# Window attention of the third layer on 32x64 and 64x64 array tiles, with the rotation on VectorE alone

## The diff under test

In the scores, each head's 32 channels are contracted on their own on a 32x64 array tile, one for each of four heads and two windows, so k needs no zeros and one plain copy brings q and k out of PSUM. P is stored without its zero halves: the 64 keys of a head of group 0 and of the same head of group 1 share the 128 columns, and four transposes take the place of eight. The values run on 64x64 array tiles, and v is laid out for them by four copies. The scores buffer in PSUM and that of the transposed P go from two buffers to one. The two products of the rotation that GpSimd did move to VectorE, two memsets go, and all slots are written out.

```diff
@@ buffers
-        vx = sb("vx", [P, RING, HEADS, VW], F32)
-        qT = sb("qT", [P, 2, G, P], F32)
-        kT = sb("kT", [P, 2, G, HG, P], F32)
-        pb = sb("pb", [P, 2, HEADS, P], F32)
-        pT = sb("pT", [P, 2, HEADS, P], F32)
+        vx = sb("vx", [P, RING, 2, HG, VW], F32)
+        qkT = sb("qkT", [P, 2, 2 * G, P], F32)
+        pb = sb("pb", [P, 2, HG, G * WT], F32)
+        pT = sb("pT", [P, 2, HG, P], F32)
-        psS = ctx.enter_context(nc.psum_tensor("psS", [P, 2, NT], F32))
-        psP = ctx.enter_context(nc.psum_tensor("psP", [P, 2, 2, NT], F32))
-        psO = ctx.enter_context(nc.psum_tensor("psO", [P, NT], F32))
+        psS = ctx.enter_context(nc.psum_tensor("psS", [P, HG, NT], F32))
+        psP = ctx.enter_context(nc.psum_tensor("psP", [P, NT], F32))
+        psO = ctx.enter_context(nc.psum_tensor("psO", [P, G, NT], F32))
@@ slots
-            for s in range(SLOT0):
-                body(fixed(s))
-            with engine.Fori(0, (SLOT1 - SLOT0) // RING) as r:
-                for b in range(RING):
-                    body(lambda k: (r * RING + (SLOT0 + b - k), (SLOT0 + b - k) % RING, r + (SLOT0 + b - k) // RING))
-            for s in range(SLOT1, PAIRS + LAG):
+            for s in range(PAIRS + LAG):
                 body(fixed(s))
@@ GpSimd
-            nc.gpsimd.memset(pb[:, :, :, :].rearrange("p b h n -> p (b h n)"), 0.0).then_inc(zeroed, 1)
-            nc.gpsimd.memset(kT[:, :, :, :, :].rearrange("p b g h n -> p (b g h n)"), 0.0).then_inc(zeroed, 1)
-            nc.gpsimd.memset(vx[:, :, :, HD:VW].rearrange("p b h o -> p (b h o)"), 1.0).then_inc(zeroed, 1)
-            pool.wait_ge(tab_in, 16)
+            nc.gpsimd.memset(vx[:, :, :, :, HD:VW].rearrange("p b w h o -> p (b w h o)"), 1.0).then_inc(zeroed, 1)
-            def rotate(i):
...
-                nc.gpsimd.tensor_tensor(o[:, :, 0], x[:, :, 1], s[:, :, 0], ALU.mult).then_inc(t2_done, 1)
-                nc.gpsimd.tensor_tensor(o[:, :, 1], x[:, :, 0], s[:, :, 1], ALU.mult).then_inc(t2_done, 1)
@@ VectorE, rope1
+                x = qkv[:, b, 0:2 * C].rearrange("p (n two) -> p n two", two=2)
+                s = tab[:, 1, :].rearrange("p (n two) -> p n two", two=2)
+                o = t2[:, b % 2, :].rearrange("p (n two) -> p n two", two=2)
+                if again(i, 2):
+                    dve.wait_ge(r_ready, i - 1)
+                nc.vector.tensor_tensor(o[:, :, 0], x[:, :, 1], s[:, :, 0], ALU.mult).then_inc(t2_done, 1)
+                nc.vector.tensor_tensor(o[:, :, 1], x[:, :, 0], s[:, :, 1], ALU.mult).then_inc(t2_done, 1)
@@ ScalarE
-                nc.scalar.activation(qT[:, b % 2, :, :], A[:, 0:G, :], ACT.Copy)
-                for h in range(HG):
-                    on = slice(h * HD, (h + 1) * HD)
-                    last = nc.scalar.activation(kT[on, b % 2, :, h, :], A[on, G:2 * G, :], ACT.Copy)
-                last.then_inc(a_ready, 1)
+                nc.scalar.activation(qkT[:, b % 2, :, :].rearrange("p s n -> p (s n)"), psA[:, :], ACT.Copy).then_inc(a_ready, 1)
-                nc.scalar.activation(vx[:, b, :, 0:HD], qkv[:, b, 2 * C:3 * C].rearrange("p (h d) -> p h d", d=HD), ACT.Copy).then_inc(vx_ready, 1)
+                for g in range(G):
+                    for w in range(2):
+                        on, to = slice(w * WT, (w + 1) * WT), slice(g * WT, (g + 1) * WT)
+                        last = nc.scalar.activation(vx[to, b, w, :, 0:HD], qkv[on, b, 2 * C + g * P:2 * C + (g + 1) * P].rearrange("p (h d) -> p h d", d=HD),
+                                                    ACT.Copy)
+                last.then_inc(vx_ready, 1)
-                for w in range(2):
-                    on = slice(w * WT, (w + 1) * WT)
-                    last = nc.scalar.activation(pb[on, b % 2, :, w * WT:(w + 1) * WT], sh[on, b % 2, :, :], ACT.Exp, scale=SCALE)
-                last.then_inc(e_ready, 1)
+                nc.scalar.activation(pb[:, b % 2, :, :].rearrange("p h n -> p (h n)"), sh[:, b % 2, :, :, :].rearrange("p h g m -> p (h g m)"),
+                                     ACT.Exp, scale=SCALE).then_inc(e_ready, 1)
@@ TensorE, scores
-                if again(i, 2):
-                    pe.wait_ge(sh_ready, i - 1)
+                if again(i, 1):
+                    pe.wait_ge(sh_ready, i)
                 for g in range(G):
                     for w in range(2):
                         on = slice(w * WT, (w + 1) * WT)
-                        last = nc.tensor.matmul(psS[on, b % 2, g * HG * WT:(g + 1) * HG * WT], qT[:, b % 2, g, on], kT[:, b % 2, g, :, on],
-                                                start=True, stop=True)
+                        for h in range(HG):
+                            rows = slice(h * HD, (h + 1) * HD)
+                            last = nc.tensor.matmul(psS[on, h, g * WT:(g + 1) * WT], qkT[rows, b % 2, g, on], qkT[rows, b % 2, G + g, on],
+                                                    start=True, stop=True, tile_position=(h * HD, w * WT))
@@ TensorE, transpose_p
-                for h in range(HEADS):
-                    last = nc.tensor.transpose(psP[:, b % 2, h // HG, h % HG * P:(h % HG + 1) * P], pb[:, b % 2, h, :], ident)
+                if again(i, 1):
+                    pe.wait_ge(p_ready, i)
+                for h in range(HG):
+                    last = nc.tensor.transpose(psP[:, h * P:(h + 1) * P], pb[:, b % 2, h, :], ident)
@@ TensorE, values
-                for h in range(HEADS):
-                    last = nc.tensor.matmul(psO[:, h * VW:(h + 1) * VW], pT[:, b % 2, h, :], vx[:, b, h, :], start=True, stop=True)
+                for h in range(HG):
+                    for w in range(2):
+                        on = slice(w * WT, (w + 1) * WT)
+                        for g in range(G):
+                            rows = slice(g * WT, (g + 1) * WT)
+                            last = nc.tensor.matmul(psO[on, g, h * VW:(h + 1) * VW], pT[rows, b % 2, h, on], vx[rows, b, w, h, :],
+                                                    start=True, stop=True, tile_position=(g * WT, w * WT))
```

More of the change, by code:

```diff
@@ L1977, in layer2_windows @@
         rqk = sb("rqk", [P, 2, 2 * C], F32)
-        vx = sb("vx", [P, RING, HEADS, VW], F32)
-        qT = sb("qT", [P, 2, G, P], F32)
-        kT = sb("kT", [P, 2, G, HG, P], F32)
-        mx = sb("mx", [P, 2, HEADS], F32)
-        sh = sb("sh", [P, 2, HEADS, WT], F32)
-        pb = sb("pb", [P, 2, HEADS, P], F32)
-        pT = sb("pT", [P, 2, HEADS, P], F32)
-        rs = sb("rs", [P, 2, HEADS], F32)
-        ob = sb("ob", [P, RING, HEADS, HD], F32)
-        psA = ctx.enter_context(nc.psum_tensor("psA", [P, NT], F32))
-        psS = ctx.enter_context(nc.psum_tensor("psS", [P, 2, NT], F32))
-        psP = ctx.enter_context(nc.psum_tensor("psP", [P, 2, 2, NT], F32))
-        psO = ctx.enter_context(nc.psum_tensor("psO", [P, NT], F32))
+        vx = sb("vx", [P, RING, 2, HG, VW], F32)
+        qkT = sb("qkT", [P, 2, 2 * G, P], F32)
+        mx = sb("mx", [P, 2, HG, G], F32)
+        sh = sb("sh", [P, 2, HG, G, WT], F32)
+        pb = sb("pb", [P, 2, HG, G * WT], F32)
+        pT = sb("pT", [P, 2, HG, P], F32)
+        rs = sb("rs", [P, 2, G, HG], F32)
+        ob = sb("ob", [P, RING, G, HG, HD], F32)
+        psA = ctx.enter_context(nc.psum_tensor("psA", [P, NT], F32))
+        psS = ctx.enter_context(nc.psum_tensor("psS", [P, HG, NT], F32))
+        psP = ctx.enter_context(nc.psum_tensor("psP", [P, NT], F32))
+        psO = ctx.enter_context(nc.psum_tensor("psO", [P, G, NT], F32))
+        S = psS[:, :, 0:G * WT].rearrange("p h (g m) -> p h g m", m=WT)
+        O = psO[:, :, 0:HG * VW].rearrange("p g (h d) -> p g h d", d=VW)
         tab_in = sem("w2_tab_in")
@@ L2011, in layer2_windows @@
         block = ctx.enter_context(nc.Block())
-        SLOT0, SLOT1 = 2 * RING + 2, PAIRS
         def slots(engine, body):
@@ L2059, in scatter @@
                 nc.gpsimd.indirect_dma_start(out=Os, out_offset=bass.IndirectOffsetOnAxis(ap=pos[:, i:i + 1], axis=0),
-                                             in_=ob[:, i % RING, :, :].rearrange("p h d -> p (h d)"), in_offset=None).then_inc(out_done[i % RING], 16)
-            def rotate(i):
[L2064 to L2069, removed]
-                nc.gpsimd.tensor_tensor(o[:, :, 0], x[:, :, 1], s[:, :, 0], ALU.mult).then_inc(t2_done, 1)
-                nc.gpsimd.tensor_tensor(o[:, :, 1], x[:, :, 0], s[:, :, 1], ALU.mult).then_inc(t2_done, 1)
+                                             in_=ob[:, i % RING, :, :, :].rearrange("p g h d -> p (g h d)"), in_offset=None).then_inc(out_done[i % RING], 16)
             for i in range(RING - 1):
                 gather(i)
-            rotate(0)
             for i in range(PAIRS + LAG + LATE):
-                if i + 1 < PAIRS:
-                    rotate(i + 1)
                 if RING - 1 <= i + RING - 1 < PAIRS:
@@ L2099, in maximum @@
             def maximum(i, b, r):
-                S = psS[:, b % 2, :].rearrange("p (h m) -> p h m", m=WT)
```

(41 more changed lines are left out.)

## What the kernel has to compute

```python
def _L2_conv_ref(x, router_w1, ..., proj_w, proj_b):
    # DIM = 256, HEADS = 8, HD = 32, WS = 8, NEXP = 8, SCALE = HD ** -0.5
    xf = x.reshape(-1, C)
    h = jax.nn.relu(xf @ router_w1.T + router_b1)
    router_probs = jax.nn.softmax(h @ router_w2.T + router_b2, axis=-1)
    route_prob_max = jnp.max(router_probs, axis=-1)
    routes = jnp.argmax(router_probs, axis=-1)
    qkv = _moe_linear(xf, routes, qkv_w, qkv_b).reshape(Bs, H, W, 3 * C)
    qw = _window_partition(qkv, WS).reshape(-1, WS * WS, 3 * C)
    qkv5 = qw.reshape(B_, N, 3, HEADS, HD).transpose(2, 0, 3, 1, 4)
    q, k, v = (qkv5[0], qkv5[1], qkv5[2])
    q = _rope2(q.reshape(-1, WS, WS, HD)).reshape(B_, HEADS, N, HD)
    k = _rope2(k.reshape(-1, WS, WS, HD)).reshape(B_, HEADS, N, HD)
    attn = jax.nn.softmax(q * SCALE @ k.swapaxes(-2, -1), axis=-1)
    out = (attn @ v).swapaxes(1, 2).reshape(B_, N, C)
    out = _window_reverse(out.reshape(-1, WS, WS, C), WS, Bs, H, W)
    of = _moe_linear(out.reshape(-1, C), routes, proj_w, proj_b)
    return (of * route_prob_max[:, None]).reshape(Bs, H, W, C)

x = x + _L0_conv_ref(_gn(x), ...)   # convolutions and full attention
x = x + _L1_conv_ref(_gn(x), ...)   # nearest code of 1024
x = x + _L2_conv_ref(_gn(x), ...)   # the layer that the change touches
x = x + _L3_conv_ref(_gn(x), ...)   # convolution chain
```

## The kernel as it stood

| | before |
|---|---|
| median of the runs | 2614.61 us |
| profiled execution, time | 2612.8 us |
| profiled execution, span | 2610.9 us |
| TensorE busy, share of span | 89% |
| VectorE busy | 78% |
| ScalarE busy | 55% |
| GpSimd busy | 14% |
| mean granted TensorE clock | 0.947 |

### Profiler output for the unedited kernel

How to read it: one execution, slowest core, us unless ns; L and a number is a source line. 1 busy time by engine, 2 the same in 40 slices (tenths; PEclk the granted TensorE clock), 3 DMA queues, 4 the chain that set the end, 5 groups by cost and what they waited for, 6 DMA issues and landing times. The chain is left out here.

```text
span 2610.9 us, 52016 instructions
## 1 busy us (share of the span) xinstructions
PE 2320.8 (89%) x19150; PEld 1056.5 (40%) x19151; DVE 2025.0 (78%) x2248; ACT 1445.4 (55%) x1917; POOL 372.3 (14%) x355
## 2 busy tenths in 40 slices
PE   4979999997999999999999999799719868875999
PEld 1434444443343333333333333345515457752333
DVE  5989798796999999999999999779312289537323
ACT  6242332311999999999999999323201178625111
POOL 4000000000000000000000000035140067327000
PEclk9989999998999999999999999999759989886999
DMA  5010020102500000000000000231415543241001
GB/s 209 1 27 25 25 49 33 51 1 42 117 10 10 11 10 11 10 11 10 11 10 11 10 11 10 108 157 32 164 62 173 185 136 105 81 147 51 1 1 65
DMA packets 89515, 142.97 MB, mean 55 GB/s; under 512 B 32706, under 2 KB 66370, under 8 KB 86210
## 3 DMA queue, kind: packets, MB, share of 16 engines
q1 hardware_dynamic: 80578, 110.39, 13.2%
q0 software_dynamic: 8704, 29.37, 3.6%
HBM read 87.30 MB, written 52.43 MB: 54 GB/s over the span
## 5 line engine op out<-in xcount | busy, mean ns | idle before, releaser
L1201 ACT ACTIVATE prob<-S 128x1024 f32<-128x1024 f32 x1024 | 950.9, 1065 | 60.2 <-PE S L1236 49.6
L1340 DVE TENSOR_TENSOR acc<-acc,prob 128x1024 f32<-128x1024 f32 x800 | 928.6, 1240 | 1.1 <-ACT prob L1201 1.1
L1236 PE MATMUL S<-Qst,Kst 128*32 128x512 f16 x8216 | 541.3, 380 | 22.3 <-ACT prob L1201 16.9
L1262 PE MATMUL PO<-prob,V 128*32 128x512 f32 x4096 | 532.1, 594 | 7.9 <-DVE X L1309 7.8
L1236 PEld LDWEIGHTS S<-Qst,Kst 128*32 128x32 f16 x8216 | 216.3, 97 | 469.6 <-issue 222.6
L435 PE MATMUL PT<-xflat,wreg 128*128 128x512 f16 x1440 | 317.1, 382 | 0.0
L847 DVE SCALAR_TENSOR_TENSOR X<-qpad,wd,X 128x1024 f32<-128x1024 f32 (+2 forms) x192 | 231.9, 1281 | 9.8 <-ACT X L542 9.3
L389 PE MATMUL PT<-xflat,wreg 128*128 128x512 f16 x960 | 219.0, 388 | 15.1 <-DVE wreg L788 8.2
L435 PEld LDWEIGHTS PT<-xflat,wreg 128*128 128x128 f16 x1440 | 140.4, 98 | 179.4 <-issue 8.0
L1177 POOL TENSOR_TENSOR X<-X,rsum 128x512 f32 (+1 forms) x16 | 32.5, 2033 | 988.0 <-DVE rsum L1324 988.0
L1262 PEld LDWEIGHTS PO<-prob,V 128*32 128x32 f32 x4096 | 126.5, 110 | 111.8 <-DVE X L1309 11.8
(11 more groups left out here) (272 smaller groups left out, 2542.1 us busy)
## 6 DMA issues: line engine op xcount, KB each, us to landing
qkv_by_expert<-qkvy SPq DMA_DIRECT2D x40, 384.0 KB, 2.6
Qst<-q_parts SPq DMA_DIRECT2D x68, 128.0 KB, 2.9
Kst<-k_parts SPq DMA_DIRECT2D x32, 256.0 KB, 14.3
wreg<-L_conv_W_dram SPq DMA_DIRECT2D x2, 3200.0 KB, 26.2
qkvw<-qkv_w_dram SPq DMA_DIRECT2D x2, 3072.0 KB, 14.9
tokens_by_expert<-zeros SPq DMA_DIRECT2D x5, 1024.0 KB
attended_by_expert<-zeros SPq DMA_DIRECT2D x5, 1024.0 KB
qkvxs<-tokens_by_expert SPq DMA_DIRECT2D x40, 128.0 KB, 2.3
```

The lines of the kernel that those rows point to most:

```text
L1201: nc.scalar.activation(prob[:, k % PRING, :, :], S[:, k % RING, :, :], ACT.Exp, scale=SPLIT2).then_inc(exp_done, 1)
L1236: last = nc.tensor.matmul(S[r:r + HD, k % RING, hh, :], Kst[:, g * HG + h, m * P + r:m * P + r + HD], Qst[:, g, h, :], start=True, stop=True)
L1262: last = nc.tensor.matmul(PO[h * HD:(h + 1) * HD, :], V[:, m, (g * HG + h) * HD:(g * HG + h + 1) * HD], prob[:, u % PRING, h % 2, :], star ...
L1340: nc.vector.tensor_tensor(dst, a, prob[:, (g * UN + u) % PRING, :, :], ALU.add).then_inc(dve_add, 1)
```

## Timing with the edit

The kernel now needs 1.5% less time.

| | before | after |
|---|---|---|
| median | 2614.43 us (2612.76 to 2625.43, 4 runs) | 2577.82 us (2571.31 to 2580.27, 4 runs) |
| profiled execution, time | 2612.8 us | 2580.27 us |
| span | 2610.9 us | 2578.5 us |

The medians differ by 36.6 us. The ratio of the means is 0.9847, with a 95% interval of 0.9815 to 0.988. The kernel after is faster, and its time lies outside the predicted range of 2594 to 2636 us.

The account below looks back on a forecast made before the run. TensorE was to bound a tile at 5.2 us: 26 full tiles lose about 11 us, the start returns about 8, net about +3; allowing for faster pairs, -1.6 on 2614.6 gives 2613 us, range 2594 to 2636.

Parts of the forecast that it names:

- What bounds the stage: Third layer's window attention: VectorE and TensorE share the bound before; after the change TensorE decides, at 5.2 us a tile.
- The cost of a small matmul: Scores and values: 60 ns for a small load and matmul pair, so 1.9 us each a tile.
- the two groups of four transposes: TensorE's transposes in a tile: 0.5 and 0.5 us, with the P transposes halving from 1.07 us.
- changes between array shapes: TensorE, in each tile: some 0.4 us for switching between array shapes.
- The prediction's other case: Small tiles load side by side, 45 ns a pair: VectorE bounds at 4.5 us, kernel 2598 us; chance of faster 0.26.
- VectorE's slot: VectorE's work in a tile after the change: 4.2 us, about 4.5 with gaps between dependent steps.
- The slot before: A tile of the third layer's window attention before the change: 4.77 us, between values starts at 2204.88 and 2209.65.
- The start: Start of the stage: two 1.8 us memsets ahead of the gathers and VectorE's slow steps go, about 8 us back.

## Looking back

### Why the prediction was wrong

**What bounds the stage: half right.** The prediction saw VectorE and TensorE share the bound of a tile in the kernel before, with VectorE's second rotation step stretched beside GpSimd's rotation, and it expected the stretch to go. It went: the step measured 1.67 us on average before, and 0.69 us after in every slot. But the prediction then let TensorE decide.

**The cost of a small matmul: the step that failed.** It put one recorded pair of a load and a matmul on a 32x64 or 64x64 array tile at 60 ns, half of the 117 ns of a full 128-column one, so 1.9 us each for scores and values and a slot of 5.2 us. Measured at the full clock, 32 pairs took 0.49 us for the scores and 0.67 us for the values, 15 and 21 ns a pair. TensorE's work in a slot was 0.67 + 0.66 + 0.49 + 0.66 = 2.48 us, where the prediction had 5.2 us, and at the full clock it waited 1.5 us of each slot for VectorE. Two smaller terms were off as well: the two groups of four transposes were put at 0.5 us each and took 0.66 us, and the 0.4 us for changes between array shapes did not show, as each group's matmul records begin where those of the group before end. The prediction's other case, small tiles loading side by side, went the right way, with VectorE as the bound; but its 45 ns a pair was still two to three times too high, and being faster had a chance of 0.26. That the low cost hangs on the order of the pairs was shown by changing the order alone: with 8 pairs of the values in a row on one array tile they took 2.42 us instead of 1.08 us at the same half clock. With that order in scores and values the kernel took 2616.25 us against 2619.76 us for the kernel before, so the gain was gone. With 4 pairs of the values in a row they took 1.11 us. The Trainium skill, page "TensorE: Matmul & The Clock Gate", section "The mechanism", states that a weight load overlaps running matmuls only where the row group differs. The values agree in direction: 8 pairs in a row in one row group took 76 ns each, 2 in a row 34 ns. But 4 in a row took 35 ns each, hardly more than 2 in a row.

**VectorE's slot: mis-sized.** Its work was summed rightly, 4.2 us with two half products of 0.42 us each, but 0.3 us of gaps were added. The operations follow each other so closely that their records overlap by some 0.05 us, and the slot is 3.82 us.

**The slot before: read from one slot.** The prediction took 4.77 us a tile from one slot. Over 24 tiles the mean was 4.87 us, so this base was only 0.1 us low, but by balance: up to about 2180 us the stretched step took 2.1 to 2.8 us against 2.04 us in the row that was read, and in the last slots the stretch faded out. A tile got shorter by 4.87 - 3.82 = 1.05 us, over 24 tiles 25.1 us, where the prediction had it grow by 0.4 us.

**The start: right in kind, too small; the end: left out.** The prediction gave the start 8 us, for two memsets fewer and the first tiles without slow steps. It got 12.0 us: the output scaling of the second tile came 33.5 us after the stage's start instead of 45.5 us. The first gather is issued 0.75 us after the start instead of 3.8 us. That is not the memsets' doing alone: with the rotation still on GpSimd and the memsets gone it was issued at 3.8 us all the same, after a wait for the rotation table. The last six tiles, in slots that have no new tile to rotate and that the prediction did not price, fell from 19.9 us (2244.27 to 2264.17) to 14.6 us (2218.08 to 2232.70). Together, 12.0 + 25.1 + 5.3 = 42.4 us.

**The main cause.** The stage fell from 183.0 to 140.6 us because three engines close to each other were all relieved. VectorE lost 2.93 - 1.37 = 1.56 us a tile of stretch in its two rotation steps and took on 2 x 0.42 us of products, while TensorE and ScalarE, 88.3 and 89.7 us busy of 100 before against VectorE's 93.2, fell far enough to let it run without waiting. Each of the two parts alone gave a share, and stopped at an engine that it had not relieved. With the rotation on VectorE alone the kernel took 2598.17 us against 2619.76 us, a slot of 4.46 us and a stage of 167.4 us, with ScalarE busy for 97% and TensorE for 96% of it. With the small array tiles and their layouts alone it took 2596.52 us, a slot of 4.41 us and a stage of 156.4 us, with VectorE busy for 96%. The two together gave 3.82 us, 140.6 us and a ratio of 0.9847; the shares of the stage, 15.6 and 26.6 us, add up to the whole. Written-out slots alone gave a ratio of 1.0 (0.9977 to 1.0024). Of the tiles' share it stays open how much is TensorE's relief and how much ScalarE's: they were not separated. The tiles' gain with VectorE still bound has two parts in the traces, VectorE's idle time, 0.34 against 0.18 us a slot (6.77% of 5.06 and 4.16% of 4.41 us), and its busy time, 4.72 against 4.23 us. Of the latter, 0.34 us is that the two rotation steps fell from 2.93 to 2.59 us; why the collision got shorter was not tried.

### What to carry to other kernels

Before pricing a move of work between engines, look at whether an operation on VectorE takes much longer in some slots than in others, and what GpSimd does then: here a product of 0.68 us took up to 2.83 us, so taking 1.7 us of GpSimd's work onto VectorE as 0.84 us made VectorE faster. Do not price small matmuls on different array tiles from full ones, and do not put many in a row on one array tile: here eight pairs of the values in a row instead of two cost 1.34 us a slot at the half clock, and with that the whole gain. And take a slot's time as a mean over the stage, and for every engine ask what it is busy for, because with three engines at 93, 90 and 88% busy the relief of one pays only until the next one binds.

### What the runs showed of the hardware

- In the window 2125 to 2225 us the mean granted clock was 0.98 before and 0.59 after: TensorE ran at the full 2.4 GHz from 2150 to 2165 us, busy for 2.6 to 3.5 of every 5 us, and then at half of it, 1.2 GHz. That cost nothing: from 2150 to 2170 us the mean was 0.91, from 2190 to 2210 us 0.50, and the slot was 3.82 us in both. There was no room left, though, as at the half clock a matmul was on record all the time. With 8 pairs in a row on one array tile the half clock went with a slot of 5.16 us that TensorE bound. The windows of the kernel after:

```profile
2130.00:2150.00 20.00, 20.00 (x392) 15.12 (x376) 19.39 (x43) 15.35 (x37) 11.80 (x11) 0.52 0.45 144
2150.00:2170.00 20.00, 13.00 (x377) 9.92 (x380) 19.29 (x42) 15.05 (x36) 12.37 (x11) 0.91 0.43 134
```

  VectorE did 43 and 42 operations in the two, at 0.52 and at 0.91.

- The start of the stage differs by 13 us between the traces, after code that no kernel here changes. With full array tiles it is 2079.49 us (slots written out alone), 2081.87 (before) and 2083.74 (rotation alone); with small ones it is 2088.17 (tiles alone), 2090.56 (8 pairs in a row) and 2092.83 (after). But it is 2081.05 with 4 pairs in a row, on another chip than the other experiments, in a kernel that differs from the one after only in the order of 16 matmuls. Over 1860 to 1920 us the mean granted clock was 0.80, 0.78, 0.75, 0.71, 0.73, 0.73 and 0.78 in these seven. There is one trace of each, so whether the late start came with the change or with the execution is not shown. The stage's own time, from 183.0 to 140.6 us, is the firmer number.

- In the full slots VectorE's operation is the one that gets long in the collision, whichever record starts first: at 2165.97 us it starts 0.55 us ahead of GpSimd's first product and at 2207.06 us 0.18 us behind it. Both times it ends 0.56 us after GpSimd's second product, while GpSimd's take 0.85 us each. It was the other way round where VectorE's operation started during GpSimd's first product and just ahead of the second: from 2229.94 us VectorE's took 0.77 us, and GpSimd's second one, from 2230.03 us, 1.39 us.
